# A transformer layer on one core: c2p stores on ScalarE's queue, the joining stage's inputs loaded in attention, the down weights loaded ahead of the rounds

**Trace summary.** The page is one execution under the profiler, slowest core; times in us unless marked ns, Lnnn a source line. Parts: engine busy times, 40 slices in busy tenths (PEclk is TensorE's granted clock), DMA queues, the critical chain, the costliest instruction groups (busy, mean ns, idle before and its releaser), DMA issues. The chain is left out here.

```text
span 893.6 us, 14402 instructions
## 1 busy us (share of the span) xinstructions
PE 784.6 (88%) x4916; PEld 670.6 (75%) x4916; DVE 546.3 (61%) x1222; ACT 451.2 (50%) x1127; POOL 268.2 (30%) x285
## 2 busy tenths in 40 slices
PE   4896899899999677799999999999999994589996
PEld 3783778687778565679898888878988893478884
DVE  3234566576564174376677566666757667579983
ACT  1202444354343244365765674576667563567774
POOL 5100223232232156031212121122213112367774
PEclk9996799899797698899999999999999997899999
DMA  5237888888886412400020002000100000000000
GB/s 162 91 123 203 216 229 218 220 228 224 215 220 177 149 39 44 123 1 1 2 69 1 1 1 72 1 1 1 63 8 1 1 1 0 1 1 19 19 18 30
DMA packets 86710, 71.37 MB, mean 80 GB/s; under 512 B 27183, under 2 KB 80747, under 8 KB 86635
## 3 DMA queue, kind: packets, MB, share of 16 engines
q1 hardware_dynamic: 84699, 69.24, 28.9%
q10 hardware_dynamic: 1936, 1.17, 0.5%
HBM read 41.43 MB, written 28.97 MB: 79 GB/s over the span
## 5 line engine op out<-in xcount | busy, mean ns | idle before, releaser
L664 POOL TENSOR_TENSOR soft<-soft,neg_top 112x448 f32<-112x448 f32 x64 | 59.6, 932 | 200.2 <-DVE neg_top L687 200.2
L595 PE MATMUL log_ps<-rhs,lhs 128*112 128x112 f32 x512 | 71.7, 290 | 11.8 <-DMA lhs<-p2c_scratch 11.6
L1225 POOL TENSOR_TENSOR h_tail<-x_T,h_head 128x448 fp32r<-128x448 f32 x24 | 36.3, 1530 | 145.5 <-DVE x_T L1402 105.3
L635 ACT COPY prob_T<-pt_ps 112x448 f32<-112x448 f32 x64 | 34.2, 534 | 89.5 <-PE pt_ps L605 89.5
L595 PEld LDWEIGHTS log_ps<-rhs,lhs 128*112 128x112 f32 x512 | 64.2, 202 | 16.9 <-DMA lhs<-p2c_scratch 15.4
L683 DVE TENSOR_TENSOR soft<-log_ps,c2p 112x448 f32<-112x448 f32 x64 | 39.8, 623 | 43.0 <-PE log_ps L595 42.8
L615 PEld LDWEIGHTS o_ps<-v_tok,prob_T 112*112 112x112 f32 x512 | 59.2, 195 | 8.3 <-ACT prob_T L635 8.3
L615 PE MATMUL o_ps<-v_tok,prob_T 112*112 112x17 f32 x512 | 61.4, 263 | 4.2 <-ACT prob_T L635 1.2
L673 DVE COPY p2c_staged<-rel_ps 112x896 f32<-112x896 f32 x32 | 34.9, 1091 | 45.4 <-PE rel_ps L575 45.4
L649 ACT COPY c2p_staged<-rel_ps 112x896 f32<-112x896 f32 x32 | 29.0, 905 | 55.1 <-PE rel_ps L575 55.1
L769 POOL TENSOR_SCALAR ctx_rstd<-ctx_ssq 125x4 f32<-125x4 f32 x15 | 2.9, 193 | 144.5 <-ACT ctx_squares L763 144.2
(11 more groups left out here) (259 smaller groups left out, 2174.7 us busy)
## 6 DMA issues: line engine op xcount, KB each, us to landing
p2c_scratch<-p2c_staged SPq DMA_DIRECT2D x32, 392.0 KB, 4.7
ctx_rows<-in_ctx_dram SPq DMA_DIRECT2D x5, 1500.0 KB
lhs<-p2c_scratch SPq DMA_DIRECT2D x32, 224.0 KB, 3.3
c2p_scratch<-c2p_staged SPq DMA_DIRECT2D x32, 168.0 KB, 3.5
c2p<-c2p_scratch SPq DMA_DIRECT2D x32, 168.0 KB, 4.0
c2p_scratch<-c2p_staged SPq DMA_DIRECT2D x32, 128.0 KB, 2.9
c2p<-c2p_scratch SPq DMA_DIRECT2D x32, 128.0 KB, 4.0
q_scratch<-qk_T SPq DMA_DIRECT2D x8, 448.0 KB, 2.9
```

The costliest lines, as they stand in the source:

```text
L595: mm = pe.matmul(log_ps[0:S, q, i * S:(i + 1) * S], lhs[:, d, 4 * q + i], rhs[:, d, 4 * q + i], start=True, stop=True)
L664: pool.tensor_tensor(t, t, neg_top[:, v % 3, quad(q)].unsqueeze(2).broadcast_to([S, 4, S]), ALU.add).then_inc(s_sub, 1)
L1225: pool.tensor_tensor(h_tail[:, k], h[:, k], h_head[:, k], ALU.subtract).then_inc(s_ht, 1)
```

**Timings so far.**

- time, median of 3 runs (lowest, highest): 899.87 us (895.39, 905.75)
- the profiled execution: time, span: 895.3 us, 893.6 us
- TensorE (PE) busy: 784.6 us, 88%
- VectorE (DVE), ScalarE (ACT), GpSimd (POOL) busy: 546.3, 451.2, 268.2 us
- attention, about 66 to 296 us: DMA engines busy, 100 to 284 us: 0.87 to 0.90
- idle of TensorE ahead of the logits (line 595) that ended with a DMA into lhs: 11.6 us
- idle of GpSimd in the joining stage that ended with the DMA of Wo: 7.0 us
- the early weights (2 MB) in attention: first issue, last landing after its issue at 277.81: 275.50, 7.6 us
- granted clock at the start of the rounds: 360 to 366, 366 to 371, 371 to 383 us: 1.00, 0.65, 0.86

**Task.**

```
x = layernorm(x + attention(x))      # 16 heads of 16; logits = q.k + c2p + p2c, causal softmax,
                                     # c2p, p2c: products with a table of 128 relative positions,
                                     # each row read at an offset of its own; out @ Wo + bo
x = layernorm(x + slots(x, ctx))     # 3 rounds: q = rmsnorm(h) Wq, k and v from rmsnorm(ctx),
                                     # softmax over the slots, GRU cell on h
x = layernorm(x + ffn(x))            # 704 hidden, silu(gate)*up; inputs and weights of each product
                                     # rounded to FP4 in blocks of 16
```

**Change tried.** The two c2p stores of a unit are issued by ScalarE, between its second copy of probabilities and its second exponential. SyncE keeps the p2c store and the six loads. x, Wo and bo of the joining stage are loaded after the last unit's loads, into buffers of their own, and attention's block waits for them. In the joining stage the second context group and the feed-forward's down weights are loaded; the rounds quantise the down weights first. The squares of the context are made at the same place in every round, and not later in the first. A debugging path is dropped.

```diff
@@ project_and_attend / decoder_kernel
+            x_in = far.enter_context(nc.sbuf_tensor("x_again", [P, NT, D], F32, side="right"))
+            wo = far.enter_context(nc.sbuf_tensor("wo", [P, KT, D], F32, side="right"))
+            bo = far.enter_context(nc.sbuf_tensor("bo_row", [P, D], F32, side="right"))
@@ attend, sync
             def store(v):
                 if not unit(v):
                     return
-                i, d = v % STAGES, v % RING
-                sp.wait_ge(s_ce, v + 1)
-                after(sp, s_in[d], 96 * (v // RING))
-                sp.dma_start(c_scr[d, 0:CUT, :, 2 * (S - CUT):2 * S], st_c[0:CUT, i, :, 2 * (S - CUT):]).then_inc(s_st[i], 16)
-                sp.dma_start(c_scr[d, CUT:S, :, 0:2 * S], st_c[CUT:S, i]).then_inc(s_st[i], 16)
+                i = v % STAGES
                 sp.wait_ge(s_pe, v + 1)
                 sp.dma_start(p_scr[v], st_p[:, i].rearrange("s h n -> s (h n)")).then_inc(s_st[i], 16)
...
             for v in range(NU + 1):
                 store(v)
                 load(v - 1)
+            sp.dma_start(x_in[:, :], a["x"].rearrange("b s d -> (b s) d").rearrange("(t p) d -> p t d", p=P)).then_inc(s_early, 16)
+            sp.dma_start(wo[:, :, :], a["Wo"].rearrange("(k p) n -> p k n", p=P)).then_inc(s_early, 16)
+            sp.dma_start(bo[:, :], row(a["bo"], P)).then_inc(s_early, 16)
             sp.wait_ge(s_pm, NU)
             for name, t in early.items():
                 sp.dma_start(t, a[name].rearrange("(k p) n -> p k n", p=P)).then_inc(s_early, 16)
-            sp.wait_ge(s_early, 16 * len(early))
+            sp.wait_ge(s_early, 16 * (3 + len(early)))
@@ attend, scalar
+            act.wait_ge(s_scr, 16 * (B // 2 + RING))
...
+            def store_c2p(v):
+                if not unit(v):
+                    return
+                i, d = v % STAGES, v % RING
+                act.wait_ge(s_ce, v + 1)
+                after(act, s_in[d], 96 * (v // RING))
+                act.dma_start(c_scr[d, 0:CUT, :, 2 * (S - CUT):2 * S], st_c[0:CUT, i, :, 2 * (S - CUT):]).then_inc(s_st[i], 16)
+                act.dma_start(c_scr[d, CUT:S, :, 0:2 * S], st_c[CUT:S, i]).then_inc(s_st[i], 16)
+
             for t in range(-LEAD, NU):
                 evac(t, 0)
                 expo(t + 1, 0)
                 evac_c2p(t + LEAD)
                 evac(t, 1)
+                store_c2p(t + LEAD)
                 expo(t + 1, 1)
@@ join_and_fold, sync (its loads of bo, x and Wo, and the waits for them on GpSimd and TensorE, go)
             prep.load(sp, 0, 0)
+            sp.wait_ge(prep.s_ctx[0], 16)
+            sp.wait_ge(prep.s_one, 1)
+            prep.load(sp, 1, 1)
+            sp.dma_start(w_dn[:, :, :], a["w_down"].rearrange("(k p) i -> p k i", p=P)).then_inc(s_dn, 16)
+            sp.wait_ge(s_dn, 16)
@@ rounds, sync
-            sp.dma_start(w_dn[:, :, :], a["w_down"].rearrange("(k p) i -> p k i", p=P)).then_inc(s_w, 16)
-
-            prep.load(sp, 1, 1)
@@ rounds, scalar
-                if r:
-                    prep.square(act, rd + 3, 1 - v, r, (3 * v + r + 1) % 2, gg + 1 + v)
+                prep.square(act, rd + 3, 1 - v, r, (3 * v + r + 1) % 2, gg + 1 + v)
...
-                if r == 0:
-                    prep.square(act, rd + 3, 1 - v, r, (3 * v + r + 1) % 2, gg + 1 + v)
@@ rounds, vector: weight_piece
-                if c < 4:
-                    q, piece = q_gu, w_gu[:, bass.ds(WT * gg + 2 * c, 2)].rearrange("r t d -> r (t d)")
+                if c < 2:
+                    q, piece = q_dn, w_dn[:, gg, c * (I_FF // 2):(c + 1) * (I_FF // 2)]
                 else:
-                    q, piece = q_dn, w_dn[:, gg, (c - 4) * (I_FF // 2):(c - 3) * (I_FF // 2)]
-                dve.wait_ge(s_w, 3 * 16)
+                    q, piece = q_gu, w_gu[:, bass.ds(WT * gg + 2 * (c - 2), 2)].rearrange("r t d -> r (t d)")
+                    dve.wait_ge(s_w, 2 * 16)
```

More of the change, by code:

```diff
@@ L44, with decoder_kernel @@
 NEG = -1.0e30
-def decoder_kernel(nc, a, out, debug=None):
+def decoder_kernel(nc, a, out):
     with ExitStack() as ctx:
@@ L63, in decoder_kernel @@
         x_tok = tok[:, 0:NT * D].rearrange("p (t d) -> p t d", t=NT)
[L64 to L69, removed]
+        with ExitStack() as far:
+            x_in = far.enter_context(nc.sbuf_tensor("x_again", [P, NT, D], F32, side="right"))
+            wo = far.enter_context(nc.sbuf_tensor("wo", [P, KT, D], F32, side="right"))
+            bo = far.enter_context(nc.sbuf_tensor("bo_row", [P, D], F32, side="right"))
+            project_and_attend(nc, a, ident, qk_T, early, x_in, wo, bo, o_tok)
+            x_T = ctx.enter_context(nc.sbuf_tensor("x_T1", [P, KT, T], F32))
+            inner = ctx.enter_context(ExitStack())
             w = SlotWeights(nc, inner)
             prep = Context(nc, a, inner)
-            join_and_fold(nc, a, ident, early, o_tok, x_tok, x_T, w, prep, P, NT)
+            join_and_fold(nc, a, ident, early, o_tok, x_in, wo, bo, x_tok, x_T, w, prep, w_dn, P, NT)
+        with inner:
             rounds(nc, a, ident, x_T, w, prep, w_gu, w_dn)
@@ L174, in row @@
     return v.rearrange("(o n) -> o n", o=1).broadcast_to([parts, v.shape[0]])
[L177 to L182, removed]
 NU = 2 * B
@@ L189, with project_and_attend @@
 CUT = 64
-def project_and_attend(nc, a, ident, qk_T, early, o_tok):
+def project_and_attend(nc, a, ident, qk_T, early, x_in, wo, bo, o_tok):
     with ExitStack() as ctx:
@@ L213, in project_and_attend @@
         project(nc, a, ident, qk_T, v_tok, tab_c, tab_p, c2p, lhs, rhs, q_scr, c_scr, s_scr)
-        attend(nc, a, ident, early, qk_T, v_tok, tab_c, tab_p, c2p, lhs, rhs, q_scr, c_scr, p_scr, s_scr, o_tok)
+        attend(nc, a, ident, early, x_in, wo, bo, qk_T, v_tok, tab_c, tab_p, c2p, lhs, rhs, q_scr, c_scr, p_scr, s_scr, o_tok)
 def project(nc, a, ident, qk_T, v_tok, tab_c, tab_p, c2p, lhs, rhs, q_scr, c_scr, s_scr):
@@ L463, in _, with attend @@
             steps(dve, NP, pairs)
-def attend(nc, a, ident, early, qk_T, v_tok, tab_c, tab_p, c2p, lhs, rhs, q_scr, c_scr, p_scr, s_scr, o_tok):
+def attend(nc, a, ident, early, x_in, wo, bo, qk_T, v_tok, tab_c, tab_p, c2p, lhs, rhs, q_scr, c_scr, p_scr, s_scr, o_tok):
     HP = HH // 2
@@ L507, in attend @@
         s_o = sem("inverse_sums_then_o_ready")
-        s_early = sem("early_weights_in")
+        s_early = sem("join_inputs_in")
         block = ctx.enter_context(nc.Block())
@@ L789, in turned, with join_and_fold @@
                      banks[:, i, 0:KT * 2 * MP].rearrange("p (k m) -> p k m", k=KT)).then_inc(self.s_cte, 1)
-def join_and_fold(nc, a, ident, early, o_tok, x_tok, x_T, w, prep, TP, NT):
+def join_and_fold(nc, a, ident, early, o_tok, x_in, wo, bo, x_tok, x_T, w, prep, w_dn, TP, NT):
     NG = 6
     AHEAD = 5
-    PARTS = (0, 2, 8, NT)
     with ExitStack() as ctx:
@@ L805, in sem @@
             return ctx.enter_context(nc.semaphore(name))
-        wo = sb("wo", [P, KT, D])
-        bo = sb("bo_row", [TP, D])
         wq, wk, wih, whh = (early[n] for n in ("xWq", "xWk", "xgru_wih", "xgru_whh"))
@@ L818, in join_and_fold @@
         neg_half = sb("neg_half", [TP, 1])
-        x_in = sb("x_again", [TP, NT, D])
         o_T = sb("o_T", [P, KT, T])
@@ L831, in join_and_fold @@
         pair = (f_ps[:, 0:2], f_ps[:, 2:4])
-        s_w = sem("join_weights_in")
         s_fw = sem("fold_weights_in")
         s_rw = sem("row_weights_in")
-        s_x = [sem(f"x_again_in_{i}") for i in range(3)]
+        s_dn = sem("down_weights_in")
         s_wt = sem("ih_hh_transposed")
@@ L868, in _ @@
         def _(sp):
[L869 to L874, removed]
             for t, v in ((slot_w[:, :], a["xslot_norm_w"]), (in_row[:, :], row(a["in_row"], P))):
@@ L886, in _ @@
             pool.wait_ge(s_c, 1)
-            pool.wait_ge(s_w, 32)
             def xb(t):
                 if t < NT:
-                    pool.wait_ge(s_x[sum(t >= lo for lo in PARTS[1:-1])], 16)
                     pool.tensor_tensor(x_in[:, t], x_in[:, t], bo[:, :], ALU.add).then_inc(s_xb, 1)
@@ L1046, in project_o @@
                 after(pe, s_ya, t - 1)
-                if t == 0:
-                    pe.wait_ge(s_w, 32)
                 for k in range(KT):
@@ L1383, in one @@
                 if r == R - 1:
-                    wait_apart(dve, (s_w, 3 * 16), s_gh, rd + 1)
+                    wait_apart(dve, (s_w, 2 * 16), s_gh, rd + 1)
                     for k in range(KT):
```

**Forecast.** The prediction took SyncE's issuing queue to limit attention, with TensorE next. It summed 10 us from attention and 8 from the rounds' start, less 1 for joining inputs, to 17 us: 882 us, range 868 to 894.

**Effect.** Faster: a run takes 4.9% less time than it did.

The changed kernel takes 857.68 us (median of 4 runs, 855.96 to 858.24); the kernel before took 902.81 us in the same comparison (4 runs, 895.39 to 906.96). The ratio is 0.9506 with a 95% interval of 0.9435 to 0.9576: 45 us faster. The profiled executions, 893.6 and 856.5 us of span, are only 37.1 us apart, because the profiled run of before was the fastest of its four, which spread over 12 us, and those of the changed kernel over 2.3 us.

What follows compares the result with a forecast made beforehand.

Steps and rivals of the forecast that it cites:

- the start of the rounds: Rounds' start: loading earlier and quantising down weights first removes TensorE's 6 us wait, plus about 2 us of low clock.
- the joining stage's inputs: End of attention: inputs moved there double the bytes to land and may cost 1 us.
- both named mechanisms: Attention: moving two stores relieves SyncE's limiting queue, 10 us; rounds' start: the wait for down weights goes, 8 us.
- the attention term: Attention: with two stores on ScalarE's queue, TensorE's 5.77 us becomes the period; at most 14 us, taken as 10.
- the reordered squares: Rounds: making the context squares at another place was expected to give little, with no figure.
- the 14 us: Attention: upper bound of the gain, at most 0.45 us a unit times 32, before allowing for busy DMA engines.
- strongest way to the other side: Attention: DMA engines set the pace, ScalarE's stores delay TensorE half a microsecond a unit; 908 us, no separate chance given.
- The joining stage: Joining stage: no gain expected, as the first product with Wo started directly behind TensorE's own transposes.

**Why the prediction was wrong.**

The prediction was 882 us (868 to 894), by 10 us from attention, 8 us from the start of the rounds and 1 us lost to the joining stage's inputs, which were to land at the end of attention. Measured were 857.68 us. The direction and both named mechanisms held; the step that failed is the size of the attention term, 10 us where attention gained 26.8, and the reordered squares, put at little, gave 4.5 more.

**The main cause: SyncE's issues set the pace of attention, and the term was mis-sized.** Before, SyncE's nine DMA issues of a unit took 5.93 us of a mean period of 6.46 us, the rest went in the short gaps between them, and TensorE waited for the operands. With the two c2p stores issued by ScalarE, SyncE's issues take 4.20 us, TensorE is the limit, and the period is 5.68 us; attention went from 230.4 to 203.7 us. With only these two stores put back on SyncE, the kernel took 887.22 us: 29.5 of the 45 us hang on them. With SyncE's transfers of the changed kernel cut so that it issues eleven times a unit, the same bytes on the same two queues, it took 896.52 us, with SyncE issuing with hardly a pause. With the two loads of q moved to ScalarE in place of the stores it took 863.94 us, so most of the gain does not need these two stores. What share of an issue's length is stall, and what the stall depends on, stays open. The estimate had three errors:

- It took the period before from one unit, 6.22 us. That was one of the shortest; the mean between 105 and 260 us was 6.46 us, with periods of up to 7.41 us.
- It took TensorE's own period from one unit, 5.77 us (201.30 to 207.07). At the same granted clock of 1.00, other units of that trace repeat in 5.67 us (118.74 to 124.41 to 130.08), and after the change nearly all do. The two errors together turned 0.78 us a unit into 0.45: 14 us over 32 units instead of 25.
- It cut the 14 us to 10 because the DMA engines were 0.87 busy. They went to 0.91 to 0.94 and 251 to 257 GB/s, and TensorE's wait for the read-back operand lhs fell from 11.6 to 0.6 us. In the kernel with eleven issues they were 0.80 to 0.82 busy. A high share of the DMA engines was not the limit here.

On TensorE most of the gain shows as clock and not as waits: its idle time in attention fell by 9.5 us and the time of the same 1792 products by 17.3 us, since the granted clock, which had stood at 0.50 for 34.1 us between 94 and 248 us, was 1.00 from 100 to 248 us. The low clock did not set the pace of before: SyncE hardly waited for the work (2.1 us in all for the copies that its p2c stores take), so at full clock TensorE would have waited longer for its operands.

The prediction's strongest way to the other side was that the DMA engines set the pace and that ScalarE's stores, ahead of its second exponential, delay TensorE by half a microsecond a unit. The stores cost TensorE nothing that shows: its period is 5.67 us, as in the units without a wait when the stores are on SyncE.

The Trainium skill, "DMA: Bandwidth & Descriptors", section "Issuing engines are not separate DMA queues", says that DMAs from several engines run on the same 16 DMA engines, and that issuing from several saves only the issue time, "which is usually small relative to the DMA itself". The runs agree that the issue time is what was saved: with that time spent again on SyncE, eleven issues and the second queue kept, all of the gain in attention was gone (239.6 us). One issue is indeed short beside its transfer (0.54 us for the smaller c2p store, which landed in a median of 2.9 us), but transfers overlap and the issues of one queue do not, so that nine of them took 5.93 of 6.46 us. That the DMA engines are the same 16 no run here tests.

**The start of the rounds: right.** The wait for the down weights was forecast to give 6 us and the clock behind it 2 us. With the squares put back late and all else as changed, the first round is 32.10 us against 41.02 us before: 8.9 us, for the earlier load and the new order of the weights together; no run separates the two. After the change the granted clock was 1.00 from 336 to 359 us, where before it had been 0.65 and 0.86 in the stretches behind the idle time.

**The reordered squares: forecast as little, worth 4.5 us.** With them put back behind the update heads, each group's first round took 1.1 us longer (4.5 us for the four) and the kernel 862.99 us. Late squares let GpSimd scale the context rows just when VectorE multiplies its gates: the second of two products took 2.32 us (388.36 to 390.68 in the trace before) instead of 0.62 us, and ended 0.49 us behind GpSimd's operation (387.88 to 390.19). With the squares early the scaling runs beside VectorE's reductions, which stay at 0.51 us. Of the 8.7 us that the gate products were busy less, only these 4.5 us showed in the rounds. The prediction gave no reason for "little" and did not look at what the squares release. The Trainium skill, "SBUF — State Buffer", section "Who interferes with whom", says that a VectorE instruction with two SBUF inputs contends with a GpSimd instruction that reads SBUF, and that the order of issue decides which of them blocks. The trace agrees: both gate operands lie in SBUF; the second product, which started behind GpSimd's operation, took 2.32 us, and GpSimd's operation, which started behind the first product, took 2.31 us where it takes 1.89 us elsewhere.

**The joining stage: right.** It was expected to gain nothing, and took 54.09 us before and 54.11 us after, although its inputs were already there: its first product with Wo followed TensorE's transposes in both. The 1 us that the extra bytes were to cost at the end of attention did not show: the last of these loads landed at about 270.1 us, and VectorE's last operation of attention ran until 272.6 us.

**What to carry to other kernels.**

Where one queue issues many small transfers, add up the lengths of its issues and the gaps between them in a period, from the mean of many periods and not from one: if they fill it and the queue waits for nothing, another issuing engine can give back the difference to the next limit, and cutting transfers in two can take it away again. Read the next limit's own period from units in which that engine does not wait. When an operation moves, look at what it releases on the other engines and which of their operations that will run beside.

**What the runs showed of the hardware.**

- An issue on SyncE's queue took from 0.32 us (p2c store, changed kernel) to about 0.6 us, and the second c2p load stalled to a median of 1.38 to 1.62 us where all three stores of a unit were on SyncE's queue, and 0.81 us where the c2p stores were on ScalarE's. What the stall depends on was not settled: it was longer with seven issues and 1280 KB a unit on the queue (1.62 us) than with nine and 1392 KB (1.38 us).
- Cutting a transfer in two did not halve its issue: the 224 KB lhs load took a median of 0.47 us before and its halves 0.43 us each.
- VectorE's product of two SBUF operands took 2.32 us instead of 0.62 us beside GpSimd's scaling, which itself took 2.31 instead of 1.89 us; VectorE's reductions from PSUM beside the same scaling kept their 0.51 us.
